# Seven stored weight blocks made five, two formed at use, in a state-space and feed-forward layer on eight cores

## What was changed

- The DRAM copies of all units have five blocks: 0 A22, 1 A11, 2 A12, 3 S1, 4 S3. S2 and T (positions 2 and 5) are no longer stored. In a loaded unit, VectorE forms them at use (`resum`), in the step before the unit, after the eviction of position 5 (in O between the row blocks).
- In the ring, A22 and S2 take places 0 and 5 in turn from one assembled unit to the next in a buffer, so that the raw A22 comes into the place of the S2 before it, free after position 2. The raw loads are one group of three DMAs; `assemble` waits for the whole of the unit two before.
- Each of Out's units is one half (d's or out's) with five stored blocks, and the loads of a row block's two units stand together. The fold forms two blocks fewer for each.
- In the down stages VectorE adds bank and residual first, GpSimd adds ScalarE's copy second, in the order t11, t22, t12, and the store waits for GpSimd. SyncE's order changes with it.

```diff
@@ -28,6 +28,11 @@
 T_FK = (0, 2)
 T_W22, T_W21 = (5, 6), (8, 9)
+PLACE = (1, 2, None, 3, 4, 6, None)
...
+            units.append(dict(st=st, idx=idx, last=last, z=z, asm=asm,
+                              n_asm=n_asm, n_re=n_re,
+                              n_ld=n_ld[len(units) % 2], saves=0, stores=0))
             if asm:
                 n_asm += 1
             else:
+                n_re += 1
                 n_ld[(len(units) - 1) % 2] += 1
...
+        d = units[u]
+        at_ = d["z"] if i == 6 else 5 - d["z"] if i == 2 else PLACE[i]
+        if d["st"] == "FD":
+            return RG[:, u % 2, at_, 0:768]
         if m is None:
-            return RG[:, u % 2, i]
-        return RG[:, u % 2, i, 512 * m:512 * (m + 1)]
+            return RG[:, u % 2, at_]
+        return RG[:, u % 2, at_, 512 * m:512 * (m + 1)]
     def consumed(e, u, sub):
...
-                t.wait_ge(m_raw[u % 2], 32 * d["saves"])
-            else:
-                t.wait_ge(m_tail[u % 2], 16 * d["saves"])
+                t.wait_ge(m_raw[u % 2], 48 * d["saves"])
         def summed(u, pos):
             d = units[u]
             if d["asm"]:
-                n = (0, 0, 3, 1, 2, 5, 0)[pos]
+                n = (0, 0, 2, 1, 3, 5, 0)[pos]
                 if n:
                     t.wait_ge(v_asm, 5 * d["n_asm"] + n)
+            elif pos in (2, 5):
+                t.wait_ge(v_re, 2 * d["n_re"] + (1 if pos == 2 else 2))
...
+                    u = u0 + 2 * i + which
                     kind, first = chain(pos)
-                    b = 2 * pos + which
-                    w = blk(ua, b) if b < 7 else blk(ub, b - 7)
-                    src = CH if which else U
+                    if k0 == 0:
+                        weights(u, pos // 4)
+                        summed(u, pos)
+                    w, src = blk(u, pos), CH if which else U
                     for k in range(k0, k1):
...
                 return
             d = units[u]
             n = 5 * d["n_asm"]
-            v.wait_ge(m_raw[u % 2], 32 * d["saves"])
-            v.wait_ge(m_tail[u % 2], 16 * d["saves"])
+            v.wait_ge(m_raw[u % 2], 48 * d["saves"])
+            if u >= 2:
+                o = units[u - 2]
+                consumed(v, u - 2, 0)
+                consumed(v, u - 2, 1)
+                if o["asm"]:
+                    v.wait_ge(m_sraw[u % 2], 16 * o["stores"])
+                    v.wait_ge(m_save[u % 2], 16 * o["saves"])
             sz = 768 if d["st"] == "FD" else 1024
             a21 = STG[:, u % 2, 0:sz]
             tt(blk(u, 3), a21, blk(u, 6), ALU.add).then_inc(v_asm, 1)
-            tt(blk(u, 4), blk(u, 0), a21, ALU.subtract).then_inc(v_asm, 1)
             v.wait_ge(v_asm, n + 1)
             tt(blk(u, 2), blk(u, 3), blk(u, 0), ALU.subtract).then_inc(v_asm, 1)
-            v.wait_ge(v_asm, n + 3)
+            tt(blk(u, 4), blk(u, 0), a21, ALU.subtract).then_inc(v_asm, 1)
+            v.wait_ge(v_asm, n + 2)
             tt(blk(u, 5), blk(u, 1), blk(u, 2), ALU.subtract).then_inc(v_asm, 2)
+        def resum(u):
+            if u >= len(units) or units[u]["asm"]:
+                return
+            d, n = units[u], 2 * units[u]["n_re"]
+            v.wait_ge(m_w[u % 2][0], 16 * (d["n_ld"] + 1))
+            consumed(v, u - 2, 0)
+            consumed(v, u - 2, 1)
+            tt(blk(u, 2), blk(u, 3), blk(u, 0), ALU.subtract).then_inc(v_re, 1)
+            v.wait_ge(v_re, n + 1)
+            tt(blk(u, 5), blk(u, 1), blk(u, 2), ALU.subtract).then_inc(v_re, 1)
...
+                if i > 0:
+                    resum(u0 + 2 * i)
+                resum(u0 + 2 * i + 1)
                 v.wait_ge(p_pos[1], mq + 1)
...
@@ -1001,15 +1020,17 @@
                                            ALU.mult, ALU.add).then_inc(done, 1)
                 v.wait_ge(p_pos[1], mq + 1)
-                v.wait_ge(g_fk, 3 * n + 1)
+                v.wait_ge(m_fx[b][0], 16 * (n // 2 + 1))
                 out(t11, "b", v_y11)
                 v.wait_ge(p_pos[4], mq + 1)
-                v.wait_ge(g_fk, 3 * n + 3)
+                v.wait_ge(m_fx[b][2], 16 * (n // 2 + 1))
                 out(t22, "a", v_k3)
                 v.wait_ge(p_pos[5], mq + 1)
+                v.wait_ge(m_fx[b][1], 16 * (n // 2 + 1))
                 out(t12, "c", v_y12)
                 if step % 2 == 0:
                     assemble(u0 + step // 2 + 1)
+                    resum(u0 + step // 2 + 1)
                 v.wait_ge(p_pos[6], mq + 1)
...
                 v.wait_ge(v_fe, 4)
-                tt(o[:, 3], a21, o[:, 6], ALU.add).then_inc(v_ods, 1)
-                tt(o[:, 4], o[:, 0], a21, ALU.subtract).then_inc(v_ods, 1)
-                v.wait_ge(v_ods, 4 * s + 1)
-                tt(o[:, 2], o[:, 3], o[:, 0], ALU.subtract).then_inc(v_ods, 1)
-                v.wait_ge(v_ods, 4 * s + 3)
-                tt(o[:, 5], o[:, 1], o[:, 2], ALU.subtract).then_inc(v_ods, 1)
+                tt(o[:, 3], a21, o[:, 0], ALU.add).then_inc(v_ods, 1)
+                tt(o[:, 4], o[:, 1], a21, ALU.subtract).then_inc(v_ods, 1)
...
-        def raw(u, part):
+        def raw(u):
             if u >= len(units) or not units[u]["asm"]:
                 return
             d = units[u]
             src = dw[d["st"]][d["idx"]]
             sz = 768 if d["st"] == "FD" else 1024
-            if part == 0:
-                if u >= 2:
-                    o = units[u - 2]
-                    g_.wait_ge(p_pos[o["head"]], o["last"] + 1)
-                    if o["asm"]:
-                        g_.wait_ge(m_sraw[u % 2], 16 * o["saves"])
-                        g_.wait_ge(v_asm, 5 * o["n_asm"] + 5)
-                g_.dma_start(RG[:, u % 2, 0:2, 0:sz], src[:, 0:2]).then_inc(m_raw[u % 2], 16)
-                g_.dma_start(STG[:, u % 2, 0:sz], src[:, 2]).then_inc(m_raw[u % 2], 16)
-            else:
-                if u >= 2:
-                    if units[u - 2]["asm"]:
-                        g_.wait_ge(m_save[u % 2], 16 * units[u - 2]["sums"])
-                    g_.wait_ge(p_pos[units[u - 2]["tail"]], units[u - 2]["last"] + 1)
-                g_.dma_start(blk(u, 6), src[:, 3]).then_inc(m_tail[u % 2], 16)
+            if u >= 2:
+                o = units[u - 2]
+                g_.wait_ge(p_pos[2], o["last"] + 1)
+                if o["asm"]:
+                    g_.wait_ge(m_sraw[u % 2], 16 * o["stores"])
+                    g_.wait_ge(v_asm, 5 * o["n_asm"] + 5)
+                else:
+                    g_.wait_ge(v_re, 2 * o["n_re"] + 2)
+            g_.dma_start(RG[:, u % 2, 1:3, 0:sz], src[:, 0:2]).then_inc(m_raw[u % 2], 16)
+            g_.dma_start(STG[:, u % 2, 0:sz], src[:, 2]).then_inc(m_raw[u % 2], 16)
+            g_.dma_start(blk(u, 6), src[:, 3]).then_inc(m_raw[u % 2], 16)
...
@@ -1559,20 +1565,18 @@
             for step in range(8):
                 n, mq = first_step[ph] + step, m0 + step
                 b = n % 2
-                if step % 2 == 0:
-                    raw(u0 + step // 2 + 1, 1)
                 t11, t12, t22, _ = T_FX[b]
                 g_.wait_ge(a_k[0], mq + 1)
-                g_.wait_ge(m_fx[b][0], 16 * (n // 2 + 1))
+                g_.wait_ge(v_y11, n + 1)
                 tt(S[:, t11], S[:, T_FK[3 * n % 2]], S[:, t11], ALU.add).then_inc(g_fk, 1)
+                g_.wait_ge(a_k5, mq + 1)
+                g_.wait_ge(v_k3, mq + 1)
+                tt(S[:, t22], S[:, T_FK[(3 * n + 2) % 2]], S[:, t22], ALU.add).then_inc(g_fk, 1)
                 g_.wait_ge(a_k[1], mq + 1)
-                g_.wait_ge(m_fx[b][1], 16 * (n // 2 + 1))
+                g_.wait_ge(v_y12, n + 1)
                 tt(S[:, t12], S[:, T_FK[(3 * n + 1) % 2]], S[:, t12], ALU.add).then_inc(g_fk, 1)
-                g_.wait_ge(a_k5, mq + 1)
-                g_.wait_ge(m_fx[b][2], 16 * (n // 2 + 1))
-                tt(S[:, t22], S[:, T_FK[(3 * n + 2) % 2]], S[:, t22], ALU.add).then_inc(g_fk, 1)
                 if step % 2 == 1:
-                    raw(u0 + step // 2 + 2, 0)
+                    raw(u0 + step // 2 + 2)
         for k in range(16):
             g_.dma_start(f_out[:, k], dw_out[k]).then_inc(m_row[k // 2], 16)
...
                 return
             d, o = units[u], units[u - 2]
             consumed(q_, u - 2, sub)
+            if not o["asm"]:
+                q_.wait_ge(v_re, 2 * o["n_re"] + 2)
             if o["asm"]:
-                q_.wait_ge(m_sraw[u % 2], 16 * o["saves"])
-                q_.wait_ge(m_save[u % 2], 16 * o["sums"])
+                q_.wait_ge(m_sraw[u % 2], 16 * o["stores"])
+                q_.wait_ge(m_save[u % 2], 16 * o["saves"])
+                q_.wait_ge(v_asm, 5 * o["n_asm"] + 5)
             if sub == 0:
                 stored(d)
-            c0, c1 = (0, 4) if sub == 0 else (4, 7)
+            c = slice(1, 4) if sub == 0 else slice(0, 5, 4)
             sz = 768 if d["st"] == "FD" else 1024
-            q_.dma_start(RG[:, u % 2, c0:c1, 0:sz], cw[d["st"]][d["idx"]][:, c0:c1]
+            q_.dma_start(RG[:, u % 2, c, 0:sz], cw[d["st"]][d["idx"]][:, c]
```

(56 more changed lines are left out.)

140 lines of the change are left out of this document (55 added, 85 removed).

## The computation

```
u  = rmsnorm(layernorm(x)) @ in_w.T + in_b            # 1024 -> 2048
u  = u * sigmoid(same input @ gate_w.T + gate_b)
b, c, d = u @ b_w.T + b_b, u @ c_w.T + c_b, u @ d_w.T + d_b   # 2048 -> 2048 each
h_t = a * h_(t-1) + b_t                               # scan over the tokens, a = exp(-softplus(a_log))
y  = (c * h + d) @ out_w.T + out_b                    # 2048 -> 1024
x1 = x + layernorm(x) + y
z  = layernorm(x1)
out = x1 + (silu(z @ wg.T) * (z @ wu.T)) @ wd.T       # 1024 -> 3072 -> 1024, int32 weights / 127
```

## Where the time went without the edit

| what | us |
|---|---|
| median of 2 runs | 3104.06 |
| the two runs | 3295.31 and 2912.80 |
| the profiled execution | 2931.09 |
| its span, slowest core (3) | 2929.6 |
| spans of the cores | 2879.3 to 2929.6 |
| PE, DVE, ACT, POOL busy | 2646.0, 1653.1, 907.4, 912.7 |

### Its profile

The page is one execution under the profiler, slowest core; times in us unless marked ns, Lnnn a source line. Parts: engine busy times, 40 slices in busy tenths (PEclk is TensorE's granted clock), DMA queues, the critical chain, the costliest instruction groups (busy, mean ns, idle before and its releaser), DMA issues.

```text
span 2929.6 us, 41683 instructions; the slowest of 8 cores (2879.3 to 2929.6 us)
## 1 busy us (share of the span) xinstructions
PE 2646.0 (90%) x11984; PEld 1168.2 (40%) x11984; DVE 1653.1 (56%) x2398; ACT 907.4 (31%) x1487; POOL 912.7 (31%) x783
## 2 busy tenths in 40 slices
PE   5759877799999997897897899999999999899999
PEld 2324333344444443343343344444444444344443
DVE  1457666755566549652874355774556744842542
ACT  2234312114411123531451253221531113442441
POOL 3004233422211216342654232451221122433333
PEclk9879998899999999998999999999999999999999
DMA  9969999975455678579768845768555576558237
GB/s 171 214 202 225 227 191 215 217 249 189 155 171 176 204 203 203 201 191 246 172 149 233 247 151 184 222 196 251 166 162 173 173 225 219 160 163 269 76 92 239
DMA packets 208556, 569.03 MB, mean 194 GB/s; under 512 B 19920, under 2 KB 64976, under 8 KB 187344
## 3 DMA queue, kind: packets, MB, share of 16 engines
q1 hardware_dynamic: 177504, 509.74, 55.9%
q0 software_dynamic: 30832, 56.63, 13.8%
HBM read 461.96 MB, written 160.96 MB: 213 GB/s over the span
## 4 chain that ended last, share of the span: by engine, by line
PE 58%; DMA 17%; DVE 11%; issue 6%; POOL 2%; SPq 2%; ACT 2%; DVEq 0%; POOLq 0%; ACTq 0%
PE pb L305 57%; DMA c_w<-e 3%; DMA c_x<-s 3%; DVE ring L671 2%; DVE e L671 2%; DMA y<-s 2%; DMA ring<-dw_bc 2%; DVE s L671 2%; DMA s<-c_x 2%; DMA cw_bc<-ring 1%; DMA f_d<-dw_d 1%; DVE xn2b L671 1%; POOL s L1416 1%; DMA ring<-dw_a 1%; DVE hfa L671 1%
## 5 line engine op out<-in xcount | busy, mean ns | idle before, releaser
L305 PE MATMUL pb<-u,ring 128*128 128x512 bf16 x4480 | 1010.3, 383 | 67.6 <-DVE ring L671 50.0
L305 PEld LDWEIGHTS pb<-u,ring 128*128 128x128 bf16 x4480 | 440.4, 99 | 614.7 <-issue 102.3
L671 DVE TENSOR_TENSOR s<-pb,s 128x512 f32<-128x512 f32 x608 | 412.2, 688 | 428.7 <-PE pb L305 369.1
L305 PE MATMUL pb<-xn,ring 128*128 128x512 bf16 x1792 | 393.0, 381 | 31.4 <-DVE xn L671 22.2
L305 PE MATMUL pb<-xn2a,ring 128*128 128x512 bf16 x1344 | 310.0, 390 | 44.7 <-DVE s L671 24.7
L1115 ACT ACTIVATE s<-pb 128x512 f32<-128x512 f32 x320 | 189.1, 596 | 510.7 <-PE pb L305 503.0
L1416 POOL TENSOR_TENSOR s<-s 128x512 f32<-128x512 f32 x144 | 182.3, 1271 | 488.6 <-ACT s L1117 238.2
L305 PE MATMUL pb<-xn2b,ring 128*128 128x512 bf16 x1344 | 297.6, 380 | 19.0 <-DVE s L671 8.9
L1416 POOL TENSOR_TENSOR ch<-s 128x512 bf16<-128x512 f32 x96 | 130.6, 1362 | 489.9 <-DVE s L671 407.0
L1117 ACT ACTIVATE s<-pb,s_bias 128x512 f32<-128x512 f32 x192 | 131.9, 687 | 463.2 <-PE pb L305 440.5
L305 PEld LDWEIGHTS pb<-xn,ring 128*128 128x128 bf16 x1792 | 175.1, 98 | 247.6 <-issue 40.6
(11 more groups left out here) (129 smaller groups left out, 2287.7 us busy)
## 6 DMA issues: line engine op xcount, KB each, us to landing
ring<-cw_bc SPq DMA_DIRECT2D x48, 1024.0 KB, 5.6
s<-c_x SPq DMA_DIRECT2D x146, 256.0 KB, 6.2
ring<-cw_bc SPq DMA_DIRECT2D x48, 768.0 KB, 5.2
ring<-cw_o SPq DMA_DIRECT2D x32, 1024.0 KB, 6.5
c_x<-s SPq DMA_DIRECT2D x128, 256.0 KB, 7.7
ring<-cw_o SPq DMA_DIRECT2D x32, 768.0 KB, 7.1
ring<-cw_a SPq DMA_DIRECT2D x24, 1024.0 KB, 5.5
ring<-cw_fgu SPq DMA_DIRECT2D x24, 1024.0 KB, 5.2
```

The lines of the kernel that those rows point to most:

```text
L305: return t.matmul(out, lhsT, rhs, start=start, stop=stop, skip_group_check=True)
L671: return v.tensor_tensor(out, a, b, op)
```

## A guess before measuring

TensorE bounds the calm BC and O stages, VectorE some gate-up stages; DMA traffic and latency or waits on VectorE and GpSimd cost elsewhere. Gains 81 less price 40 net 41 us: 2931 - 41 = 2890 us, range 2835 to 2945.

## Timing with the edit

The edit saved 1.5% of the run time.

The median after is 2872.2 us over 11 runs (lowest 2867.1), against 2915.3 over 10 runs of the kernel before (lowest 2908.5). The ratio is 0.9847, with a 95% interval of 0.9824 to 0.9870: faster by 1.5%, measurable, and under the 2% that the prediction named as its bound. The forecast range, 2835 to 2945, holds it; its middle of 2890 was 41 us off a profiled execution of 2931; measured are 43 us between the medians, and 61 us between the two profiled executions (2931.1 and 2870.3). The next table, which takes the median core of each stage, gives 42. In some executions the cores of one die show a lower granted clock and the time is longer, and ratios and stages leave these out: so e6, with two undisturbed runs, has no ratio, and e7's stages are those of three cores of the undisturbed die.

A forecast was written before the change was run, and what follows sets the result against it.

The forecast's parts named there:

- likeliest case: Whole kernel: gains of 81 us from traffic and waits less 40 for VectorE's adds, 2890 us; chance 0.56.
- fold: Fold: fewer adds, SyncE's queue held 6.4 us less, waits for f_o's stores 3.6 less; 12 us gained, ends 0 and 22.
- first BC: First BC stage: smaller stores, A22's slot alternating and a two-block late save gain 30 us, ends 10 and 60.
- down: Four down stages: earlier eviction gains 16 us, less traffic 6 in each of two stages; together 28, ends 10 and 50.
- BC at p = 2: BC stage at 1763: VectorE has no idle left in eight normalizing units, so adds cost 16 us, ends 8 and 28.
- gate-up at p = 2: Gate-up stage at 2458: 12 adds at 1 us each, read from the twin stage, cost 12 us; ends 5 and 24.
- calm BC, two: BC at 793 and 2167: adds exceed 1.93 us idle in one of two units; 4 us cost, ends 0 and 16.
- O, four: O stages: adds between row blocks and both first loads starting together cost 4 us in all, ends 0 and 24.
- 0.51 us times 32 steps: Down stages: with VectorE adding first, TensorE's 0.51 us idle at position 4 goes in every step, 16 us gained.
- Rival 1: Traffic decides more: first BC stage's latencies are all queueing, less traffic shortens every wait; 2823 us, chance 0.19.
- Rival 2: The waits stay: normalization's store loop sets the first BC stage, down stages keep late loads; 2943 us, chance 0.17.
- Rival 3: Loaded stages: VectorE becomes the bound, adds at 1.75 us hold up evictions; price 120, 3001 us, chance 0.08.

The follow-up runs named there:

- e6: Changed kernel with A22 and S2 in fixed places, A22 again loaded after position 6 and stored with the late save: two runs, 2873.3 and 2874.8 us.
- e7: Changed kernel with VectorE's list reordered around O (adds behind the last sums of U and CH, XN's sums behind the adds): ratio 0.9831 to the kernel before.
- e5: Kernel before with five-block stores and loads, no adds at use, fold's stores as before, output not the layer's: ratio 0.9896.
- e1: Kernel before with only the down stages' order changed (VectorE adds the residual first, GpSimd second, SyncE's order with it): ratio 1.0017.
- e2: Changed kernel with the down stages' old order (GpSimd's add first): ratio 0.9901 to the kernel before.
- e10: Kernel before with five-block traffic and the down stages' new order, no adds at use, output not the layer's: ratio 0.9858.
- e11: Kernel before with five-block traffic, S2 formed ahead of S3 and the late save begun after the third add, output not the layer's: ratio 0.9847.
- e3: Changed kernel with the 272 adds at use cut to two columns, all waits kept, output not the layer's: ratio 0.9779 to the kernel before.
- e4: Changed kernel with T formed three times over, so four adds per loaded unit: ratio 1.0150 to the kernel before.

## Looking back

### Why the forecast held, and which steps did not

Its likeliest case is what happened: gains from traffic and latency, less a price for VectorE's adds. That its sum (41 us) comes so near to the measured 42 is luck: the gains are 12 us under the forecast and the price is 12 us under it too, and the term of the down stages is nearly right by an addition that the runs bear out only in part. Measured figures are differences of the stage table.

| term | forecast | measured | shown by |
|---|---|---|---|
| fold | -12 | -8.6 | old fold, five kernels: mean 213.5; new, nine: 202.4 |
| first A | -6 | -4.5 | e5: traffic 3.9 |
| first BC | -30 | -23.2 | traffic 14.6, assembly's order 6.4, alternate places 2.0 |
| gate-up that assembles | -5 | -0.9 | +0.5 and -1.4 |
| down | -28 | -32.2 | e1, e2, e5, e10, e11; in part open |
| BC at p = 2 | +16 | +8.2 | e3: the adds' length 5.8; 2.4 stay with thin adds |
| gate-up at p = 2 | +12 | +4.4 | e3: all of it |
| calm BC, two | +4 | +7.1 | e3: 6.7 |
| O, four | +4 | +7.8 | p = 0 and 2: 4.8, of which 3.6 go with the list's order (e7); p = 1: 3, a wait for raw blocks |
| the rest | +4 | 0 | unchanged within 0.5 |

**Gains, 81 forecast and 69 measured.** *Fold*: the size is good (11.1 by the means over all kernels), but one half of its reasoning failed. SyncE's queue was to be held 6.4 us less; with the store behind them the D block's stores hold it for 21.3 us instead of 23.7, and the next store of normalized rows goes out at 99.63 (97.17 before). What did shrink is VectorE's work (78.6 to 69.1 us busy) and its wait for f_o's stores (12.7 to 9.4, forecast 3.6 less). *First BC*: the range of 10 to 60 held, the 30 came from a stage of 282 us that the slowest core had and one other nearly had; the median core lost 62 us (255.8 against 193.5), not 88. Traffic, taken at "39 us, if traffic were all", gives 14.6: in e5 DMA moves its bytes at 207 to 212 GB/s, not at 233 as on most cores before, so the rate of bytes was not all that set the stage. The forecast names the smaller late save but not the order in which the blocks are formed, and the two together give 6.4. Its check, waits for ring blocks at half of 50.0, came out as 11.6, of 26 to 30 on most cores before. *Assembling gate-up*: "5 us" is 0.9. VectorE, busy 99 of 110 us after, is the bound there, as the forecast itself read; the raw blocks were not. Yet with A22 late (e6) the same stage takes 5.7 us more, so late raw blocks would be felt: they had been just on time.

**Down, 28 forecast and 32.2 measured, by the wrong addition.** The forecast added 16 us for the order and 12 for traffic. Traffic alone gives 12.2, but not where it was put: 6.9 us in the two stages that were to give 12, and 5.3 in the two that were to give nothing. The order alone gives 2.9 and not 16: the step "0.51 us times 32 steps" holds in the 16 steps of the two stages with loads on time (9.6 us for 8.2) and fails in the other two, where the residual tile is late and its wait passes to VectorE (45.6 us in e1). What the order wins depends on what stands beside it. In the two last stages it is 9.6 us alone (e1), 5.7 on top of traffic (e10) and 10.4 in the changed kernel (e2); in the two that assemble it is -6.7, -2.3 and +5.5. Added up one by one, traffic 12.2, the order on top of it 3.4, the assembly's order on top of it 3.4 and the alternate places 1.9 are 20.9 us; the adds are not in it (e3: 342.1, as the changed kernel). The other 11 us come only with a combination that none of these kernels has, 7 of them in the second down stage, the one place where they are beyond what cores differ by (94.6 to 101.0 us after, 105.3 to 120.2 in e10). The assembly's order together with the order in down, on five blocks, was not run; the cause stays open.

**The price, 40 forecast and 27.5 measured.** About 3 of the 27.5 are the wait for raw blocks at the end of O at p = 1. The duration of the adds was right (1.1 us taken for p = 2, mean 1.0). What failed is the next step, that VectorE had no idle left in the normalizing units of p = 2, and that each added microsecond in them is one of the stage: 32 adds put 27 us on VectorE there, half of them in those units, and 8.2 on the stage. The path was another one too: most of it is TensorE's 6.0 us of waits for the new blocks themselves, while the waits for evictions, which the forecast priced, went from 2.7 to 3.9 us only. In the gate-up at p = 2 the price of 1 us per add was read from a twin with 24 more adds; at 12 adds it is 0.37. e4 shows what was wrong with such a reading: the cost is not a price per add. The next 12 adds in this stage do cost 1.07 us each, and over the whole kernel the first 272 cost at most 0.1 us each and the next 272 cost 0.25. A twin that is past the bend tells nothing of the first adds. In calm BC the error went the other way: after 1.93 us of idle time before the eviction a remainder of 0 to 1.5 us was forecast for half of the units, 0.25 us in the mean; measured are 7.1 us over both stages instead of 4, and the sign that they stay within 2 us of 195 was missed (198.6 and 198.7). The timeline of the changed kernel shows where (TensorE, 2106:2305):

```profile
2114.73 112.39 PE L312 MATMUL pb<-u,ring 128*128 128x512 bf16 x520 [0.71 <-ACT s L1131]
2227.75 24.33 PE L312 MATMUL pb<-u,ring 128*128 128x512 bf16 x112 [0.63 <-DVE s L893]
2252.72 7.50 PE L312 MATMUL pb<-u,ring 128*128 128x512 bf16 x34 [0.63 <-DVE s L893]
```

TensorE runs through the first 550 matmuls without waiting for VectorE; then a stall comes every 112 matmuls, two units, and waits for VectorE's eviction: four in the stage, 0.63, 0.63, 0.63 and 0.98 us, and four more in the other calm stage. So the place is the forecast's and the rhythm holds in the second part of the stage only: 8 stalls of 0.7 us in the mean in place of 16 of 0.25. In O, missed was what stands beside the adds in the list: CH's last sums behind the first adds, and the adds behind XN's sums. e7 takes 3.6 of 4.8 us back.

**The rivals.** Rival 1 (traffic decides more) is refuted by e5: all of the traffic outside the fold is worth 31 us, where the rival had 123. Rival 2 (the waits stay) failed in the first BC stage, but its remark that the down stages stay with late loads is what e1 shows. Rival 3 (VectorE becomes the bound) did not come: its line was 140 us for 272 adds; they cost 20 to 27. e4 reaches its side of no change with 544 adds.

### To carry over

Price work added to an engine that is not the bound by its idle time in the stage, and expect a bend: here the first 29 us of work in a stage of 195 cost 3.5 us, the next 27 cost 12. Where an order of two adders is swapped to take one off the path, look at what the first of them then waits for; the gain exists only while that input, here a residual tile from DRAM, is on time. And take stage lengths from several cores before sizing a gain: the slowest core's first BC stage held 26 us that the median core did not have.

### Not expected of the hardware

- GpSimd's add of two 128x1024 bf16 tiles took 2.1 us at least and 2.5 in the median, three to four times VectorE's 0.69, and beside it one scan of VectorE took 2.89 us in place of 1.28, eight times out of eight: moving 16 us of work off VectorE freed 2.5.
- In the first BC stage the landing of a store fell by more than DMA's load did. On the four cores of before with 255 us, DMA's busy share is 0.91 to 0.94 at 233 GB/s and the median landing of a 256 KB store 6.9 to 8.6 us; after, the six cores have 0.88 to 0.90, 213 to 217 GB/s and 3.9 to 5.4 us. On the slowest cores the share went from 0.94 to 0.88 and the landing from 11.7 to 4.3. With the traffic alone changed (e5) it is 5.0 to 6.1. The forecast took such latencies as fixed by an order; they moved with the traffic, though what sets them is not shown here.
- TensorE's clock rose where its waits fell: in the first BC stage the granted clock is 0.97 against 0.90 in the earlier trace rows, of 2.4 GHz, and some 930 matmuls are busy for 209.0 instead of 220.0 us. Of the 47 us between these two windows, 11 are matmuls that run faster. On the four cores of before with 255 us it was 0.93 to 0.94.
